# Sums of squares as the moving operand: the RMS norms of two MLPs in a two-layer transformer kernel

## The edit

Before, a group's four sums each take 128 tokens of `total` as the stationary operand and one column of ones as the moving operand, so that the sums come out on the tokens' partitions. Now 32 columns of ones are stationary, and 128 tokens of `total` move, in each of four column groups; the tokens are dealt out so that column group j has every fourth run of 32. The sums then lie along the free axis, each repeated on 32 partitions. A VectorE transposition of 32x32 blocks, 128x128 from PSUM, writes them to `turned`, and ScalarE takes the root of every 32nd column of that. VectorE's reciprocal moves from the step "inverse" to the group's first addition (for the second MLP, that addition itself moves back to just ahead of the second one). The bank of the sums is free after the transposition instead of after the root.

```diff
+        def column_sums(e, out, total):
+
+            for j in range(P // HP):
+                own = total.rearrange("p (n j t) -> p n j t", j=P // HP, t=HP)[:, :, j, :]
+                m = e.matmul(out[j * HP:(j + 1) * HP, 0:P], const[:, C_ONE:C_ONE + HP], own, start=True, stop=True, skip_group_check=True)
+            return m
+
+        def token_sums(M):
+
+            return M.turned[:, :].rearrange("p (n t) -> p n t", t=HP)[:, :, 0]
...
-                    for n in range(GRP):
-                        m = e.matmul(out[:, n:n + 1], M.total[:, g % 2, n * P:(n + 1) * P], const[:, C_ONE:C_ONE + 1],
-                                     start=True, stop=True, skip_group_check=True)
-                    m.then_inc(signals["mi_sum"], 1)
+                    column_sums(e, out, M.total[:, g % 2, :]).then_inc(signals["mi_sum"], 1)
...
-                    act.wait_ge("mi_sum", g + 1)
+                    act.wait_ge("mi_turn", g + 1)
...
-                    e.activation(M.root[:, g % 2, :], bank[mlp_ring.bank("inverse", g)][:, 0:GRP], ACT.Sqrt,
+                    e.activation(M.root[:, g % 2, :], token_sums(M), ACT.Sqrt,
...
-                    dve.wait_ge("mi_root", g + 1)
-                    e.reciprocal(M.inv[:, g % 2, :], M.root[:, g % 2, :]).then_inc(signals["mi_inv"], 1)
+                    dve.wait_ge("mi_sum", g + 1)
+                    dve.wait_ge("mi_root", g)
+                    e.transpose(M.turned[:, :], bank[mlp_ring.bank("inverse", g)][:, 0:P]).then_inc(signals["mi_turn"], 1)
...
+                    if n == 0:
+                        dve.wait_ge("mi_root", g + 1)
+                        e.reciprocal(M.inv[:, g % 2, :], M.root[:, g % 2, :]).then_inc(signals["mi_inv"], 1)
...
-                    dve.wait_ge("mi_root", SEGS + g + 1)
-                    e.reciprocal(M.inv[:, g % 2, :], M.root[:, g % 2, :]).then_inc(signals["mi_inv"], 1)
-                    dve.wait_ge("mi_inv", SEGS + g + 1)
-                    add_out(dve, g, 0)
+                    dve.wait_ge("mi_sum", SEGS + g + 1)
+                    dve.wait_ge("mi_root", SEGS + g)
+                    e.transpose(M.turned[:, :], bank[relu_ring.bank("inverse", g)][:, 0:P]).then_inc(signals["mi_turn"], 1)
...
-                    add_out(dve, a[0], a[1] // 2)
+                    g, n = a[0], a[1] // 2
+                    if n == 1:
+                        dve.wait_ge("mi_root", SEGS + g + 1)
+                        e.reciprocal(M.inv[:, g % 2, :], M.root[:, g % 2, :]).then_inc(signals["mi_inv"], 1)
+                        dve.wait_ge("mi_inv", SEGS + g + 1)
+                        add_out(dve, g, 0)
+                    add_out(dve, g, n)
```

More of the change, by code:

```diff
@@ L68 @@
 ln_stat ln_aggr ln_std ln_rstd ln_x
-mx_turn mx_hi mx_lo mh_sum mh_gate mh_dve mh_hi mh_sq_act mh_lo mh_total mi_sum mi_root mi_inv my_sum my_added
+mx_turn mx_hi mx_lo mh_sum mh_gate mh_dve mh_hi mh_sq_act mh_lo mh_total mi_sum mi_turn mi_root mi_inv my_sum my_added
 ra_turn ra_xT rq_sum rv_sum rq_bias rv_copy rq_cos rq_sin rq_rot rq_turn rq_hi rq_lo
@@ L306, in mlp_tiles @@
             m.total = sb("total", [P, 2, T], F32)
+            m.turned = sb("turned_sums", [P, P], F32)
             m.root = sb("root", [P, 2, GRP], F32)
@@ L336, in program @@
                 M1.total = sb("total", [P, 2, T], F32)
+                M1.turned = sb("turned_sums", [P, P], F32)
                 M1.root = sb("root", [P, 2, GRP], F32)
@@ L924, in mlp_take @@
             if had:
-                pe.wait_ge(*(("mi_root", had[1] + 1) if had[0] == "inverse" else
+                pe.wait_ge(*(("mi_turn", had[1] + 1) if had[0] == "inverse" else
                              ("mx_lo", mlp_order.nth(*had) + 1)))
@@ L1222, in relu_take @@
             if had:
-                pe.wait_ge(*(("mi_root", SEGS + had[1] + 1) if had[0] == "inverse" else ("mx_lo", 2 * SEGS + relu_order.nth(*had) + 1)))
+                pe.wait_ge(*(("mi_turn", SEGS + had[1] + 1) if had[0] == "inverse" else ("mx_lo", 2 * SEGS + relu_order.nth(*had) + 1)))
             return bank[relu_ring.bank(*key)]
@@ L1324, in relu_act @@
                     g, = a
-                    act.wait_ge("mi_sum", SEGS + g + 1)
+                    act.wait_ge("mi_turn", SEGS + g + 1)
                     act.wait_ge("mi_inv", SEGS + g - 1)
-                    e.activation(M.root[:, g % 2, :], bank[relu_ring.bank("inverse", g)][:, 0:GRP], ACT.Sqrt,
+                    e.activation(M.root[:, g % 2, :], token_sums(M), ACT.Sqrt,
                                  bias=rms_eps[:, :], scale=1.0 / (MLP * HP)).then_inc(signals["mi_root"], 1)
```

## The program it belongs to

```python
# first MLP
gu = jnp.einsum('bsd,hd->bsh', x, wq_gu)
gate, up = jnp.split(gu, 2, axis=-1)
h = jax.nn.silu(gate) * up
hn = rms_norm(h)                    # h * rsqrt(mean(h*h) + eps)
return jnp.einsum('bsh,dh->bsd', hn, wq_p)
...
# second MLP
h = jnp.einsum('bsd,hd->bsh', x, w1)
h = jnp.square(jax.nn.relu(h))
hn = _rms_norm(h)
return jnp.einsum('bsh,dh->bsd', hn, w2)
```

## Where the time went without the edit

| what | before |
|---|---|
| time, median of 3 runs | 1355.51 us (1353.11 to 1357.59) |
| time of the profiled execution | 1353.03 us |
| span of the profiled execution | 1351.2 us |
| TensorE matmul busy, whole span | 1229.2 us (91%) |
| VectorE, ScalarE, GpSimd busy | 741.9 (55%), 940.1 (70%), 448.2 (33%) |
| one-column sums of the first MLP (L978), matmuls | 64, median 250 ns; their weight loads 192 ns |
| one-column sums of the second MLP (L1273), matmuls | 64, median 250 ns; their weight loads 192 ns |
| VectorE block transposition 128x512 from PSUM (L1800) | 32, mean 717 ns |

### One profiled run, no edit

The page is one execution under the profiler, slowest core; times in us unless marked ns, Lnnn a source line. Parts: engine busy times, 40 slices in busy tenths (PEclk is TensorE's granted clock), DMA queues, the critical chain, the costliest instruction groups (busy, mean ns, idle before and its releaser), DMA issues.

```text
span 1351.2 us, 22425 instructions
## 1 busy us (share of the span) xinstructions
PE 1229.2 (91%) x8360; PEld 584.8 (43%) x8360; DVE 741.9 (55%) x1485; ACT 940.1 (70%) x1411; POOL 448.2 (33%) x383
## 2 busy tenths in 40 slices
PE   6779989899789989979978999999999999989998
PEld 2446555555555656655641112222222222246665
DVE  2237877878658998877861122223222322276776
ACT  5224444345248777713429999999999999988884
POOL 4414644536115344466546010001000100034552
PEclk8889999999889999989998999999999999999999
DMA  9896899888710000003320111101111000000001
GB/s 263 140 130 116 133 139 136 138 132 129 74 48 1 1 1 1 1 1 101 102 90 20 42 32 32 32 25 32 43 38 39 25 24 25 1 1 16 33 24 56
DMA packets 74146, 81.55 MB, mean 60 GB/s; under 512 B 8240, under 2 KB 62256, under 8 KB 74032
## 3 DMA queue, kind: packets, MB, share of 16 engines
q1 hardware_dynamic: 74032, 80.06, 30.5%
HBM read 54.86 MB, written 25.17 MB: 59 GB/s over the span
## 4 chain that ended last, share of the span: by engine, by line
PE 18%; ACT 17%; issue 16%; POOL 4%; DVE 2%; ACTq 0%; POOLq 0%; DVEq 0%
ACT prob L1784 16%; PE psum L1286 4%; POOL prob L1547 4%; PE psum L1255 4%; PE psum L1765 3%; PE psum L1754 2%; PE psum L1726 2%; PE psum L1265 1%; DVE x L392 1%; PE psum L991 1%; PE psum L1273 0%; PE psum L1464 0%; PE psum L1245 0%; ACT gate L1307 0%; POOL k_stack L1552 0%
## 5 line engine op out<-in xcount | busy, mean ns | idle before, releaser
L1784 ACT ACTIVATE prob<-psum 128x1024 f32<-128x1024 f32 x512 | 472.2, 1224 | 3.3 <-PE psum L1754 0.5
L1765 PE MATMUL psum<-prob,v_all 128*32 128x512 f32 x2048 | 274.3, 607 | 0.0
L1754 PE MATMUL psum<-q_stack,k_stack 51*128 51x512 f16 x1024 | 187.7, 389 | 28.7 <-issue 5.3
L1754 PEld LDWEIGHTS psum<-q_stack,k_stack 51*128 51x128 f16 x1024 | 45.0, 93 | 299.3 <-ACT prob L1784 280.1
L1800 DVE STREAM_TRANSPOSE turned<-psum 128x512 f32<-128x512 f32 x32 | 22.9, 717 | 243.6 <-PE psum L1765 243.6
L971 PE MATMUL psum<-xT,w_first 128*128 128x512 f16 x512 | 123.0, 387 | 8.0 <-ACT gate L1012 4.8
L1181 POOL TENSOR_TENSOR total<-total,square_h 128x512 f32<-128x512 f32 x56 | 81.8, 1461 | 129.9 <-ACT square_h L1032 121.1
L470 POOL TENSOR_TENSOR tq_diff<-tq_mag,tq_raw 128x512 f32<-128x512 bf16 x8 | 9.3, 1165 | 278.6 <-DVE tq_mag L457 278.6
L730 DVE TENSOR_TENSOR scored<-psum,decay 128x512 f32<-128x512 f32 x128 | 85.5, 682 | 28.4 <-PE psum L568 28.1
L1386 POOL TENSOR_TENSOR hidden<-gate 128x512 f32<-128x512 f32 x64 | 73.5, 1148 | 79.6 <-ACT gate L1307 73.4
L535 PE MATMUL psum<-xT,w_qkvu 128*128 128x512 f32 x128 | 72.2, 697 | 9.5 <-DMA w_qkvu<-in_w_qkvu 9.4
(11 more groups left out here) (188 smaller groups left out, 2180.5 us busy)
## 6 DMA issues: line engine op xcount, KB each, us to landing
parts_dram<-parts SPq DMA_DIRECT2D x32, 384.0 KB, 3.8
q_stack<-parts_dram SPq DMA_DIRECT2D x96, 128.0 KB, 9.4
k_stack<-parts_dram SPq DMA_DIRECT2D x96, 128.0 KB, 10.0
parts_dram<-parts SPq DMA_DIRECT2D x32, 256.0 KB, 2.8
q_stack<-parts_dram SPq DMA_DIRECT2D x96, 64.0 KB, 2.1
k_stack<-parts_dram SPq DMA_DIRECT2D x96, 64.0 KB, 2.1
xT<-in_xT SPq DMA_DIRECT2D x8, 512.0 KB, 8.6
x<-in_x SPq DMA_DIRECT2D x4, 1024.0 KB, 10.9
```

Source lines behind the costliest of these rows:

```text
L1754: m = e.matmul(pairs[r][:, h * N:(h + 1) * N], A.k_stack[head_rows(h), s, pair, kb * P:(kb + 1) * P], A.q_stack[head_rows(h), s, pair, th ...
L1765: m = e.matmul(out_bank(n)[j * HP:(j + 1) * HP, :], v_all[:, b * TB + kb, unit * HU + j, :], A.prob[:, n % 3 * 2 + j // 2, j % 2 * N:(j % ...
L1784: e.activation(A.prob[:, buf, :], pairs[k % 3][:, :], ACT.Exp, scale=SCORE_SCALE).then_inc(signals["a_exp"], 1)
```

## A guess before measuring

The prediction took TensorE to set the pace of both MLPs: 1355.5 - 6.4 (shorter sums) + 1.5 (stalls) = 1350.6 us, with 8 chances in 10 for 1347 to 1356 us.

## Timing with the edit

Change in run time: +1.2%.

The changed kernel is slower: 1370.43 us, median of 4 runs (1365.65 to 1374.58), against 1354.31 us for 4 runs of the kernel before (1351.36 to 1357.59). The ratio is 1.0117, with a 95% interval of 1.0076 to 1.0159. The profiled execution took 1370.8 us, with a span of 1369.0 us, 17.8 us longer than before.

A forecast was written before the change was run, and what follows sets the result against it.

The forecast's parts named there:

- The sums on TensorE: Four sums of a group, both MLPs: 0.82 us become an estimated 0.4 us, freeing about 0.4 us in each of 16 groups.
- That the second MLP would follow TensorE: Both MLPs: what leaves TensorE's queue leaves the time if helpers keep up; the second's end gains little over one group's share.
- all stalls together: Whole kernel: 1.5 us allowed for stalls, with TensorE's two-block lead over ScalarE just covering the later root.
- case for a slower kernel: Root delay costs 1.1 us per first-MLP group, later additions 0.4 us per second-MLP group: 12 us lost, 1361 us; slower 0.09.
- The longer chain of sum, transposition, root and reciprocal: Stands against the gain: transposition an estimated 0.2 us, but reached only behind VectorE's own queue.
- The first MLP: the delay: ScalarE would start the root some 2.2 us later, since VectorE reaches the transposition only behind its own queue.
- TensorE's lead: First MLP: TensorE runs two blocks ahead of ScalarE, which should just cover the root's 2.2 us delay.
- the 6.4 us that were forecast before stalls: Both MLPs: about 0.4 us freed on TensorE in each of 16 groups, 6.4 us in all.

## Afterwards

### Why the prediction was wrong

The forecast was 1350.6 us, a gain of 4.9 us; the change cost 1.17%, about 16 us.

The main cause of the loss is the order of VectorE's work in the second MLP. The change moves the first addition of each group from the step "inverse" to just ahead of the second addition. In between, VectorE's list has the layer norm of the previous group, 2.23 us in the trace, and a subtraction. TensorE's projection of the group's third 128 tokens needs the PSUM bank that the addition frees, and it waited for it in seven of the eight groups, 1.34 to 2.71 us each and 16.4 us in all, where it had not waited before. With nothing moved but that layer norm, to behind the first two additions, the waits were gone and the kernel took 1346.98 us, a ratio of 0.9971 to the kernel before (0.9948 to 0.9994).

**The sums on TensorE: right.** An estimated 0.4 us was to be freed in each of 16 groups; the trace shows 0.82 us become 0.36 us, so 0.46 us, and group to group 0.34 us in the second MLP and 0.36 us in the first.

**That the second MLP would follow TensorE: wrong, and this is the step that failed.** The prediction held that what leaves TensorE's queue leaves the time as long as the other engines keep up. Its sum spoke of the later additions only for the kernel's end, and gave all stalls together 1.5 us; the waits for those additions alone were 16.4 us. It should have followed the moved addition through one ordinary group: what stands ahead of it in VectorE's list now, and who waits for it. The row of the layer norm in the kernel before (1.38 us, just behind the addition and its statistics) was there to be read. The prediction's case for a slower kernel (1361 us) named the right place, but gave it 0.4 us a group, where the waits were up to 2.71 us, and put most of its loss, 8.8 us, in the first MLP.

**The longer chain of sum, transposition, root and reciprocal: seen, but for the wrong MLP.** With the old sums kept and only the addition moved, the waits were up to 1.35 us, 8.9 us in all, and the kernel took 1359.53 us (ratio 1.0058). The new form doubles the longest of them. The layer norm's own root on ScalarE stands behind the root that waits for the transposition, which makes most of another 1.00 us, and TensorE arrives 0.35 us sooner. The transposition itself, an estimated 0.2 us, measured 0.30 us. What TensorE saved in these groups was waited away at the same spot.

**Where the loss in the second MLP lies.** In the profiled execution, from the first group's sums to the last group's, the second MLP took 134.22 us in place of 117.54 us, 16.7 us more. In this stretch TensorE waited 15.05 us for the additions in six groups. Two of these groups were 1.66 and 1.35 us longer than the others with the same wait, at a lower granted clock (0.60 and 0.55 in the stretches behind the wait): 3.0 us. Beside its wait a group is longer by about 0.17 us (20.32 us is 17.44 + 2.71 + 0.17), six times, 1.0 us; this is put down to the restart behind the wait and was not tried. The shorter sums gave back about 2.4 us, 0.34 us in each of seven groups. 15.05 + 3.0 + 1.0 - 2.4 = 16.65 us. The seventh wait, 1.34 us, lies behind the last group's sums.

**The first MLP: the delay was over-sized, the gain for the most part not kept.** The prediction had the root start 2.2 us later and stay covered by TensorE's lead. It came 0.85 us later, since ScalarE's table load ran ahead of the wait, and it was covered in ordinary groups, which went from 22.49 to 22.13 us. But the one group that also scales the attention's weights grew from 29.53 to 30.67 us, and two short waits of about 0.4 us came at the end. With the change in the first MLP alone the kernel took 1350.63 us, ratio 0.9998 (0.9987 to 1.0009).

With the first addition of the second MLP put back directly behind the transposition, ahead of the layer norm, the kernel took 1349.05 us (0.9977, 0.9962 to 0.9992). So of the 6.4 us that were forecast before stalls, some 3 to 4 us can be had by either order of addition and layer norm, by the middle of two intervals that reach from 0.8 to 7 us.

### What to carry to other kernels

When a change delays an instruction on an engine that works through a list in order, go through the list from its old place to its new one: everything in between now runs ahead of it, and whoever waits for it waits for all of that. Do this for an ordinary repetition and not only for the end, since waits of 1.3 to 2.7 us in seven groups outweighed 0.46 us saved in each of sixteen. A gain on the bottleneck engine arrives where that engine sets the pace; here the one group in which it waited for others gave back most of what the rest had gained.

### What the runs showed of the hardware that was not expected

The same four layer-norm operations on VectorE took 1.38 us in the kernel before, when GpSimd was not at work, and 2.23 us after and 2.87 us with the layer norm moved behind the additions, with GpSimd's multiplications running beside them. In every layer norm of the second MLP, before and after and in all four experiments, an operation of over 0.5 us overlaps such a multiplication, and none without one took over 0.42 us. That GpSimd's work is the reason is argued from this; a run without it was not made. The Trainium skill says in "SBUF — State Buffer", section "Who interferes with whom", that such scalar operations on VectorE can use a port pair shared with GpSimd, which the instruction that issues first holds for its whole length while the other is blocked. The trace agrees in that one of the two is drawn out until the other is done: of the four in the group shown, the one that began at 1243.14 took 1.26 us, beside GpSimd's multiplication from 1243.21 to 1244.25; the one before it took 0.41 us. It does not settle the order: here VectorE's began first by its record and yet was the one drawn out, and with the layer norm moved behind the additions the one drawn out (1.11 us) began at 1240.40, behind GpSimd's at 1240.33.

A wait of TensorE of 2.70 or 2.71 us was followed by work at a granted clock of 0.60 and 0.55 behind two waits, and at 1.00 behind the one that ended at 1268.30, of the same length.

Eight f32 records with 32 columns of weights and 128 moving columns, in four column groups, held TensorE for 0.36 us, though each is on record for some 285 ns. VectorE's transposition of 128x128 from PSUM took 304 ns, 42% of the 717 ns for four times the columns.
